# Attention pass of a graph kernel: one softmax reference per group of eight edge tiles and node block, sums rescaled once per group

## Chip, cores and metric

One core of a Trainium2 chip runs the whole program as one launch. The metric is the device time of one execution in microseconds (us); smaller is better. PE is TensorE, DVE is VectorE, ACT is ScalarE, POOL is GpSimd, SP is SyncE.

## What is computed

Four graph layers run one after the other over 3125 nodes with 256 features and 53125 edges sorted by destination. The change is in the third, an attention layer with 8 heads of 32 channels:

```python
h = (x @ W).reshape(n, HEADS, C)
a_src = jnp.sum(h * att_src[None], axis=-1)
a_dst = jnp.sum(h * att_dst[None], axis=-1)
e = a_src[src] + a_dst[dst]
e = jnp.where(e > 0, e, NEG_SLOPE * e)
emax = jax.ops.segment_max(e, dst, num_segments=n)
ex = jnp.exp(e - emax[dst])
denom = jax.ops.segment_sum(ex, dst, num_segments=n)
alpha = ex / denom[dst]
out = jax.ops.segment_sum(h[src] * alpha[:, :, None], dst, num_segments=n)
```

The softmax reference emax may be any number that is the same for all edges of one node and head, as long as no exponential overflows or vanishes; a running maximum is enough if earlier sums are rescaled when it rises.

## The kernel before

Nodes lie in 25 blocks of 128. Edges lie in 440 tiles of 128, padded so that a tile belongs to one block; `win` holds the block of every tile. A group is U = 8 tiles, so there are NG = 55 groups. The attention pass (the block named e2, lines 1265 to 1596) treats group g in three steps: at step g its rows of `tab2` (256 features and 8 scores) are gathered and the maxima per edge run begin, at step g+1 the references and exponents are made, at step g+2 the messages are summed. The three tasks for three groups are interleaved in slots u = 0 to 7 of one step, in the order in which each engine's code is written; every engine takes its instructions in that order. The steps run in a loop of three groups per turn (`over_groups`), with buffers that rotate over three groups.

- POOL gathers one tile per instruction (L1340) as soon as the product of the tile 24 before is done.
- ACT builds the one-hot matrices `oh2` (L1371, L1374), keeps turned copies of them (L1356), makes the exponentials (L1360 for the scales `rr`, L1378 for the weights), copies the turned scores (L1367), the maxima turned back (L1382) and per tile the own scores of its block (L1388, L1389) and the last reference of each block (L1395, into `fin`).
- DVE copies the destinations per head (`destinations`, L1426), scans the scores for maxima of edge runs (`running`, L1434 to L1437, slot 4), makes the references of all eight tiles and their scales (`beginnings`, L1445 to L1447, slot 0; `shifts`, L1454 to L1469, slot 1), the exponents (`exponents`, L1479 to L1482, slot 5), and per tile a message (L1415), the block's sum times the scale (`scaled`, L1408 and L1410, into `tmp`) and the sum of that and the product (`add`, L1421).
- PE makes per tile a 264-column product (L1536), a product that brings the maxima to node order (L1541), one that spreads references over edges (L1547) and a transposition of the one-hot matrix (L1553), and per group four small transpositions (L1575, L1576, L1584, L1585). One product of fp32 stands in the trace as two matmul records.

After the pass the block named p2 (L1612 on) divides, normalizes and adds; it needs `fin`. Well before it, in the block named n1 (L890 on), SP stores the destinations of all tiles to `dl_d` (L906) ahead of the 25 stores of `tab1`.

## Time and profile before

| | |
|---|---|
| three runs | 3414.73 us median, 3408.66 to 3417.95 |
| the profiled execution | 3415.7 us, its span 3413.9 us |
| granted TensorE clock, mean over the span | 0.804 of full speed |
| busy over the span | PE 84%, DVE 64%, POOL 50%, ACT 25% |
| attention pass | first instruction at 1692.2 us, the block after it starts at 2587.9 us |

A share over the whole span is a mean over four layers with different limits. What matters here is the stretch from 1692 to 2589 us, 26% of the time; a step of it takes about 15.8 us.

### The profile page before, as it was taken

What the parts mean: (1) busy time and instruction counts of PE and PEld (TensorE: products, weight loads), DVE (VectorE), ACT (ScalarE), POOL (GpSimd) and SP (SyncE); (2) the same over time, 40 slices, a digit from 0 to 9 for tenths busy, and PEclk for the clock granted to TensorE, in tenths of its full rate; (3) what the DMA queues carried; (4) which work ended last, traced back from release to release, by engine and by line L of the source; (5) the groups of instructions that cost most, each with busy time, mean ns of one, the idle gap of its engine ahead of it and who ended that gap; (6) DMA issues with size and microseconds to landing.
All of it is one profiled execution on the core that took longest, in us unless ns stands there. A gap on an engine that the chain in (4) does not pass through costs nothing. (4 is left out here: it accounts for less than half of the span.)

```text
span 3413.9 us, 60231 instructions
## 1 busy us (share of the span) xinstructions
PE 2872.8 (84%) x11908; PEld 1908.2 (56%) x11909; DVE 2183.5 (64%) x5572; ACT 867.1 (25%) x2961; POOL 1693.8 (50%) x1770
## 2 busy tenths in 40 slices
PE   4779999996799999999689888898882489798885
PEld 2469999982344444446467677776771234343344
DVE  6667777765555555555578888888888432323257
ACT  2410000004400000001265656556552100000025
POOL 0047777760266666662155555554540377777700
PEclk9889999998999999999866766667665565656588
DMA  3157777772266666664122222222220333333411
GB/s 109 46 150 215 214 214 215 213 187 100 99 202 197 198 197 198 196 197 119 61 76 68 68 70 70 67 68 70 67 60 5 96 105 105 105 105 105 101 21 37
DMA packets 217335, 409.33 MB, mean 120 GB/s; under 512 B 95818, under 2 KB 117500, under 8 KB 217050
## 3 DMA queue, kind: packets, MB, share of 16 engines
q0 software_dynamic: 112640, 347.94, 35.4%
q1 hardware_dynamic: 103605, 59.11, 6.1%
q8 instruction: 95, 1.56, 0.2%
q14 instruction: 65, 0.53, 0.0%
q10 hardware_dynamic: 930, 0.18, 0.0%
HBM read 379.57 MB, written 27.52 MB: 119 GB/s over the span
## 5 line engine op out<-in xcount | busy, mean ns | idle before, releaser
L733 POOL DMA_INDIRECT edges<-tab,edges x880 | 833.4, 947 | 677.9 <-POOLq L897 160.0
L733 POOL DMA_INDIRECT acc<-tab,edges x440 | 416.1, 946 | 337.3 <-DVE edges L811 204.0
L1744 PE MATMUL ps<-edges,oh 128*128 128x256 f32 x880 | 477.0, 661 | 82.8 <-issue 34.3
L1730 DVE TENSOR_SCALAR oh<-iota_n,edges 128x128 f32<-128x128 f32 x440 | 161.3, 368 | 399.2 <-PE ps L1744 387.8
L825 DVE SCALAR_TENSOR_TENSOR big<-ps,edges 128x512 f32<-128x512 f32 x440 | 328.4, 749 | 130.3 <-PE ps L850 121.3
L1744 PEld LDWEIGHTS ps<-edges,oh 128*128 128x128 f32 x880 | 211.2, 293 | 348.8 <-issue 347.7
L848 PEld LDWEIGHTS ps<-acc,big 128*128 128x128 f32 x2640 | 365.5, 192 | 22.7
L848 PE MATMUL ps<-acc,big 128*128 128x128 f32 x2640 | 367.1, 276 | 0.0
L846 PE MATMUL ps<-acc,big 128*128 128x256 f32 x880 | 300.7, 424 | 25.0 <-DVE big L825 14.5
L1096 PE MATMUL ps<-big,acc 128*128 x880 | 263.3, 381 | 2.3 <-DVE acc L1063 2.3
L1541 PEld LDWEIGHTS ps<-stage,big 128*128 128x128 f32 x880 | 214.3, 324 | 90.2 <-ACT stage L1382 66.3
L1078 DVE TENSOR_TENSOR turned<-ps,edges 128x512 f32<-128x512 f32 x220 | 152.1, 691 | 158.2 <-PE ps L1096 158.2
L1340 POOL DMA_INDIRECT edges<-tab,edges x152 | 150.9, 993 | 188.4 <-PE ps L1536 134.1
L1421 DVE TENSOR_TENSOR acc<-tmp,ps 128x264 f32 x440 | 188.2, 428 | 74.4 <-PE ps L1536 57.0
L1541 PE MATMUL ps<-stage,big 128*128 128x16 f32 x880 | 192.9, 350 | 43.7 <-ACT stage L1382 43.7
L1096 PEld LDWEIGHTS ps<-big,acc 128*128 128x128 bf16 x880 | 86.2, 98 | 253.8 <-issue 253.7
L1104 PE MATMUL ps<-turned,oh 128*128 128x512 f32 x440 | 225.2, 593 | 0.0
L1078 DVE TENSOR_TENSOR stage<-ps,edges 128x512 f32<-128x512 f32 x220 | 152.1, 691 | 114.1 <-PE ps L1096 113.4
L1104 PE MATMUL ps<-stage,oh 128*128 128x512 f32 x440 | 224.6, 592 | 0.0
L1340 POOL DMA_INDIRECT acc<-tab,edges x144 | 144.7, 1005 | 138.0 <-PE ps L1536 125.4
L1340 POOL DMA_INDIRECT big<-tab,edges x144 | 141.6, 983 | 136.2 <-PE ps L1536 121.9
L1408 DVE TENSOR_TENSOR tmp<-acc,rr 128x256 f32<-128x256 f32 x440 | 184.4, 419 | 13.8 <-issue 10.6
(291 smaller groups left out, 4790.3 us busy)
## 6 DMA issues: line engine op xcount, KB each, us to landing
edges<-tab,edges POOLq DMA_INDIRECT x1032, 3.3
acc<-dl_d SPq DMA_DIRECT2D x55, 256.0 KB, 4.3
tab<-edges SPq DMA_DIRECT2D x48, 256.0 KB, 2.0
acc<-tab,edges POOLq DMA_INDIRECT x584, 3.7
edges<-rec_d SPq DMA_DIRECT2D x440, 4.0 KB
tab<-big SPq DMA_DIRECT2D x24, 132.0 KB
x_d<-xs SPq DMA_DIRECT2D x1, 3072.0 KB
tab<-big SPq DMA_DIRECT2D x3, 1024.0 KB
```

The costliest lines, as they stand in the source:

```text
L733: pool.indirect_dma_start(rows_at[:, u, 0:width], None, table, bass.IndirectOffsetOnAxis(reci[:, n, SRC:SRC + 1], 0)).then_inc(s_g[u], 16)
L825: dve.scalar_tensor_tensor(ohc[:, n % KD, :, :], iota_four, rec[:, n, DST:DST + 1], rec[:, n, COEF:COEF + 4].rearrange("p (c o) -> p c o", ...
L846: mm(to, k[:, 0, :], rows8[:, 1:8:2, :], start=False, stop=True, skip_group_check=True)
L848: mm(to[:, m:4:3 - m, :], k[:, 1 + m, :], rows8[:, 0:3 + 2 * m:2 + 2 * m, :], start=False, stop=True, skip_group_check=True)
L1078: dve.tensor_tensor(hidden_rows[n % 4], ps[:, SLOTS + n % XB, :], ring[:, n % U, :], ALU.max).then_inc(s_za, 1)
L1096: last = nc.tensor.matmul(ps[:, SLOTS + n % XB, :], oht1[:, b, P * (n % U):P * (n % U + 1)], one(part[:, bass.ds(ws[n], 1), :]), start=(k ...
L1104: nc.tensor.matmul(one(ps[:, in_slot(pe, ws[m], 1), :]), oh[:, m % U, :], hidden_rows[m % 4], start=False, stop=True, skip_group_check=Tru ...
L1340: pool.indirect_dma_start(ring2[b][:, u, :], None, tab2, bass.IndirectOffsetOnAxis(reci[:, n, SRC:SRC + 1], 0)).then_inc(s_g2[b], 16)
L1408: dve.tensor_tensor(tmp[:, 0:D].rearrange("p (h c) -> p h c", c=CH), a[:, 0:D].rearrange("p (h c) -> p h c", c=CH), r8.to_broadcast([P, HE ...
L1421: dve.tensor_tensor(a, tmp[:, :], ps[:, 6 + u % 2, 0:GQ], ALU.add).then_inc(s_acc, 1)
L1541: last = nc.tensor.matmul(ps[:, 4, 16 * u:16 * u + 16], oh2[b][:, u, :], fl[:, 16 * u:16 * u + 16], start=True, stop=True)
L1744: nc.tensor.matmul(one(ps[:, at, 0:D]), oh[:, u, :], ring[:, u, 0:D], start=False, stop=True, skip_group_check=True).then_inc(s_q, 1)
```

## The change

One reference is now used for all tiles of a group that belong to the same block: the scan over the eight tiles of a group is followed by a second scan over the same row, backwards, which gives each tile the largest value of its block's stretch in the group. So a block's sum needs a new scale only where a group begins in the middle of a block: `rescale` multiplies the sum of the group's first block once (L1403 and L1404 of the new file), and `add` adds the product to the sum in place. The reference of every tile is kept in `shifts_all`, one copy per group; `fin` is filled from it in p2 with 25 copies at tile numbers that are read into registers. The destinations per head are not copied and turned any more: n1 stores them eight times over to `dl8_d`, and SP loads one 64 x 128 piece per group. The one-hot matrices are built at the beginning of ACT's step. All loops over groups are written out. PE has three banks for products instead of two, and takes the products that bring the maxima in two lots of four instead of lots of three, three and two.

```diff
-                def scaled(m, b, u):
-                    wait_at_least(dve, s_acc, m)
-                    r = rr[:, b, HEADS * u:HEADS * (u + 1)]
-                    r8 = r.rearrange("p (h o) -> p h o", o=1)
-                    a = one(acc[:, bass.ds(state["w"][u], 1), 0:GQ])
-                    dve.tensor_tensor(tmp[:, 0:D].rearrange("p (h c) -> p h c", c=CH), a[:, 0:D].rearrange("p (h c) -> p h c", c=CH),
-                                      r8.to_broadcast([P, HEADS, CH]), ALU.mult)
-                    dve.tensor_tensor(tmp[:, D:GQ], a[:, D:GQ], r, ALU.mult).then_inc(s_sc, 1)
+                def rescale(k):
+                    dve.wait_ge(s_r, k)
+                    wait_at_least(dve, s_acc, k * U)
+                    a = one(acc2[:, bass.ds(ws[0], 1), 0:GQ])
+                    dve.tensor_tensor(by_head(a[:, 0:D]), by_head(a[:, 0:D]), over_heads(rr[:, k % 2, :]), ALU.mult)
+                    dve.tensor_tensor(a[:, D:GQ], a[:, D:GQ], rr[:, k % 2, :], ALU.mult).then_inc(s_sc, 1)
...
-                    dve.tensor_tensor(a, tmp[:, :], ps[:, 6 + u % 2, 0:GQ], ALU.add).then_inc(s_acc, 1)
+                    dve.tensor_tensor(a, a, ps[:, n % QB, 0:GQ], ALU.add).then_inc(s_acc, 1)
...
-                    ch.put(dve.tensor_copy(run0[:, :, 1:], kb.rearrange("p (o u) -> p o u", o=1).to_broadcast([P, HEADS, U])))
                     ch.put(dve.tensor_copy(m9[:, b, :, 0:1], m9[:, (b - 1) % B3, :, U:U + 1]))
-                    ch.put(dve.tensor_copy(sa[:, b, 0, 0:HEADS], sa[:, (b - 1) % B3, U, 0:HEADS]))
...
+                    ch.link(dve.tensor_tensor_scan(mf, resets[:, RW * k:RW * (k + 1)], mf, -BIG, ALU.add, ALU.max))
+                    back = reversed_order(mf, RW)
+                    ch.link(dve.tensor_tensor_scan(back, reversed_order(resets[:, RW * k + 1:RW * (k + 1) + 1], RW), back,
+                                                   -BIG, ALU.add, ALU.max))
...
-                    ch.link(dve.tensor_tensor(r, s9[:, 0:U, 0:HEADS], s9[:, 1:, 0:HEADS], ALU.subtract))
-                    ch.link(dve.tensor_scalar(r, r, 0.0, None, ALU.min))
-                    dve.tensor_tensor(r, r, kball[:, bass.ds(k * U, U)].rearrange("p (u o) -> p u o", o=1).to_broadcast([P, U, HEADS]),
-                                      ALU.add).then_inc(s_sh, 1)
+                    dve.scalar_tensor_tensor(rr[:, k % 2, :], sa[:, c, 2, U - 1, :], kball[:, U * k:U * k + 1], sa[:, b, 2, 0, :],
+                                             ALU.add, ALU.subtract).then_inc(s_sh, 1)
...
-                            act.activation(sself[:, u, :], one(h2[:, bass.ds(v[u], 1), D:D + HEADS]), ACT.Copy)
-                            last = act.activation(sa[:, b, u + 1, HEADS:], one(h2[:, bass.ds(v[u], 1), D + HEADS:GA]), ACT.Copy)
+                            last = act.activation(sa[:, b, 0:2, u, :],
+                                                  one(h2[:, bass.ds(v[u], 1), D:GA]).rearrange("p (s h) -> p s h", s=2), ACT.Copy)
...
-                            act.activation(one(fin[:, bass.ds(v[u], 1), :]), sa[:, bk, u + 1, 0:HEADS], ACT.Copy).then_inc(s_fin, 1)
+                        act.activation(shifts_all[:, U * k:U * (k + 1), :], sa[:, bk, 2, :, :], ACT.Copy).then_inc(s_fin, 1)
...
+                for h in range(HEADS):
+                    sp.dma_start(dl8_d.rearrange("(t q h) e -> q t h e", q=QT, h=HEADS)[:, :, h, :],
+                                 dstT.rearrange("q (t e) -> q t e", t=4)).then_inc(s_d8, 16)
...
+                for a in range(0, NW, 5):
+                    last = nc.values_load_multi_w_load_instructions(ends[0:1, a:a + 5], engines=ACT_ONLY, min_val=1, max_val=NT)[1]
+                    for w in range(a, a + 5):
+                        end = bass.ds(last[w - a] - 1, 1) if w < NW - 1 else slice(NT - 1, NT)
+                        act.activation(fin[:, w:w + 1, :], shifts_all[:, end, :], ACT.Copy).then_inc(s_f, 1)
```

On DVE, slot 0 and slot 1 of a step of the loop stood so before, from a product's sum on (ISA and REGISTER_ALU rows set addresses and wait values):

```order
L1408 ISA
L1408 TENSOR_TENSOR tmp<-acc,rr 128x256
L1410 ISA
L1410 TENSOR_TENSOR tmp<-acc,rr 128x8
L1418 REGISTER_ALU
L1421 TENSOR_TENSOR acc<-tmp,ps 128x264
L1415 TENSOR_TENSOR acc<-acc 128x256
L1408 ISA
L1408 TENSOR_TENSOR tmp<-acc,rr 128x256
L1410 ISA
L1410 TENSOR_TENSOR tmp<-acc,rr 128x8
```

Now the same two slots hold no multiplication of the sum:

```order
L1414 ISA
L1414 TENSOR_TENSOR acc<-acc,ps 128x264
L1419 TENSOR_TENSOR big<-big 128x256
L1414 ISA
L1414 TENSOR_TENSOR acc<-acc,ps 128x264
L1419 TENSOR_TENSOR big<-big 128x256
```

Two instructions of three or four per tile are gone there, and one addition and one message are left.

On PE the first half of a step stood so before (L1541 maxima, L1553 transpositions, L1547 references):

```order
L1536 MATMUL ps<-acc,big 128x264
L1541 MATMUL ps<-stage,big 128x16 x2
L1553 MATMUL ps<-ident,big 128x128 x4
L1536 MATMUL ps<-acc,big 128x264
L1553 MATMUL ps<-ident,big 128x128 x4
L1536 MATMUL ps<-acc,big 128x264
L1547 MATMUL ps<-sa,ohk 128x16 x3
L1536 MATMUL ps<-acc,big 128x264
L1575 MATMUL ps<-ident,wts 64x128
L1576 MATMUL ps<-ident,stage 64x128
```

Now, from the last slot of the step before on, with the maxima as L1507, the product as L1531, the transpositions as L1519, the references as L1513 and the turned scores as L1547:

```order
L1507 MATMUL ps<-stage,big 128x16 x8
L1531 MATMUL ps<-acc,big 128x264
L1519 MATMUL ps<-ident,big 128x128 x4
L1531 MATMUL ps<-acc,big 128x264
L1519 MATMUL ps<-ident,big 128x128 x4
L1531 MATMUL ps<-acc,big 128x264
L1513 MATMUL ps<-sa,ohk 128x16 x4
L1531 MATMUL ps<-acc,big 128x264
L1513 MATMUL ps<-sa,ohk 128x16 x4
L1547 MATMUL ps<-ident,wts 64x128
```

All eight maxima now stand in one row between the last product of a step and the first of the next; the order of products and transpositions behind them is the same, and one small transposition is gone.

## Rows read from the trace of the kernel before

**Rows 1.** Stretches: length, busy time by engine, granted clock, DMA share, GB/s.

```profile
1717.20:2568.90 851.70, 748.25 (x3226) 611.53 (x3225) 734.37 (x2839) 508.09 (x2161) 418.67 (x421) 0.68 0.25 67
2519.70:2536.46 16.76, 16.76 (x61) 13.88 (x60) 13.69 (x54) 9.46 (x41) 8.74 (x9) 0.50 0.31 63
2299.60:2315.27 15.67, 13.28 (x61) 10.95 (x60) 13.53 (x54) 9.36 (x41) 7.05 (x7) 0.71 0.25 69
2800.00:3000.00 200.00, 172.16 (x320) 76.06 (x319) 58.62 (x160) 7.74 (x18) 151.47 (x160) 0.58 0.36 104
```

**Rows 2.** Instructions of L1360: count, durations in ns, first and last start.

```profile
L1360 ACT ACTIVATE rr<-rr x55: 247/248/258, 1717.2 to 2568.9; 128x64 f32<-128x64 f32 x55
```

**Rows 3.** Groups of the pass, 1717.2 to 2568.9 us: count, busy, mean ns, idle before.

```profile
L1421 DVE TENSOR_TENSOR acc<-tmp,ps 128x264 f32 x426 | 182.2, 428 | 73.1 <-PE ps L1536 57.0 <-issue 0.2
L1408 DVE TENSOR_TENSOR tmp<-acc,rr 128x256 f32<-128x256 f32 x426 | 178.5, 419 | 13.6 <-issue 10.6
```

**Rows 4.** PE in order of time, lower clock level: start, length, idle before in brackets.

```profile
2523.31 1.23 PE L1536 MATMUL ps<-big 128*128 128x264 f32 x2
2524.33 1.30 PE L1547 MATMUL ps<-sa,ohk 128*128 128x16 f32 x6
2525.47 1.23 PE L1536 MATMUL ps<-big 128*128 128x264 f32 x2
...
2533.11 1.09 PE L1553 MATMUL ps<-ident,big 128*128 128x128 f32 x4
2533.99 1.09 PE L1536 MATMUL ps<-edges,big 128*128 128x264 f32 x2
```

**Rows 5.** PE in order of time, upper clock level, and the fall after it.

```profile
2301.56 0.69 PE L1536 MATMUL ps<-edges,big 128*128 128x264 f32 x2
2302.09 0.74 PE L1547 MATMUL ps<-sa,ohk 128*128 128x16 f32 x6
2302.68 0.71 PE L1536 MATMUL ps<-edges,big 128*128 128x264 f32 x2
...
2306.72 1.46 PE L1541 MATMUL ps<-stage,big 128*128 128x16 f32 x6 [1.03 <-ACT stage L1382]
```

**Rows 6.** DVE in order of time: a tile's cadence.

```profile
2219.28 0.43 DVE L1421 TENSOR_TENSOR acc<-tmp,ps 128x264 f32 x1
...
2219.97 0.42 DVE L1408 TENSOR_TENSOR tmp<-acc,rr 128x256 f32<-128x256 f32 x1
...
2220.57 0.43 DVE L1421 TENSOR_TENSOR acc<-tmp,ps 128x264 f32 x1
```

**Rows 7.** DVE: running, exponents, beginnings and shifts, and what follows the first two.

```profile
2207.18 0.28 DVE L1434 TENSOR_TENSOR stage<-stage 64x127 f32<-64x127 f32 x1
...
2208.40 0.41 DVE L1421 TENSOR_TENSOR acc<-tmp,ps 128x264 f32 x1
...
2209.49 0.21 DVE L1479 TENSOR_TENSOR ex<-ps,wts 128x64 f32<-128x64 f32 x1
...
2210.41 0.43 DVE L1421 TENSOR_TENSOR acc<-tmp,ps 128x264 f32 x1
...
2215.29 0.19 DVE L1426 COPY stage<-edges 128x64 f32 x1
...
2217.58 0.31 DVE L1459 TENSOR_TENSOR_SCAN m<-run,m 128x72 f32<-128x72 f32 x1
...
2218.63 0.22 DVE L1467 TENSOR_TENSOR rr<-sa 128x64 f32<-128x64 f32 x1
```

**Rows 8.** The pass's start: DVE idle until the first scan.

```profile
1706.17 0.28 DVE L1434 TENSOR_TENSOR stage<-stage 64x127 f32<-64x127 f32 x1 [12.03 <-ACT stage L1367]
```

**Rows 9.** Issues on SP's queue in n1: start, time, count.

```profile
778.39 2.59 SPq L906 DMA_DIRECT2D dl_d<-oh  x1
795.91 109.23 SPq L223 DMA_DIRECT2D tab<-edges  x24
```

**Rows 10.** ACT: eight small copies at register addresses.

```profile
2213.83 2.53 ACT L1395 ACTIVATE fin<-sa 128x8 f32 x8 [0.49 <-issue]
```

More of the change, by code:

```diff
@@ L913, in _ @@
                 sp.wait_ge(s_w, 64)
+                sp.wait_ge(s_d8, 16 * HEADS)
                 sp.wait_ge(s_xd, 32)
@@ L1296, in gnn_kernel @@
-        ex = sb("ex", [P, TH])
-        rr = sb("rr", [P, B3, TH])
-        tmp = sb("tmp", [P, GQ])
-        (s_dx, s_oh, s_as, s_t1, s_t1k, s_ch, s_fl, s_t2, s_t2k, s_mm, s_ch2, s_self, s_sh, s_r,
-         s_t4, s_t4k, s_x, s_ex, s_p, s_msg, s_sc, s_q, s_acc, s_set, s_kb, s_fin, s_sq) = sems(
-            "e2", "dst_by_head", "onehots", "scores", "turned", "turned_kept", "chain", "last",
+        aT, rst, lst, run = (small[0:TH, k * P:(k + 1) * P] for k in range(4))
+        fl = small[:, 4 * P:4 * P + 2 * TH]
@@ new lines, in gnn_kernel @@
+        big_id = small[0:TH, 5 * P:5 * P + TH]
+        dT = small[0:TH, 6 * P:6 * P + P].bitcast(BF16).rearrange("p (b n) -> p b n", b=2)
+        mt = sb("mt", [P, HEADS, U])
+        sa = sb("sa", [P, B3, 3, U, HEADS])
+        ex = sb("ex", [P, TH])
+        rr = sb("rr", [P, 2, HEADS])
+        (s_oh, s_t1, s_t1k, s_ch, s_fl, s_t2, s_t2k, s_mm, s_ch2, s_self, s_sh, s_r, s_t4,
+         s_t4k, s_x, s_ex, s_p, s_msg, s_sc, s_q, s_acc, s_set, s_kb, s_fin, s_sq, s_in, s_as) = sems(
+            "e2", "onehots", "turned", "turned_kept", "chain", "last",
@@ L1347, in _ @@
                 act.wait_ge(s_set, 4)
-                def step(g, b, cnt):
-                    k, bk = g - 1, (b - 1) % B3
-                    if has_b(g):
+                for g in range(NG + 1):
+                    k, b, bk = g - 1, g % B3, (g - 1) % B3
+                    if g < NG:
+                        wait_at_least(act, s_q, (g - 2) * U)
+                        for u in range(U):
+                            last = act.activation(oh2[b][:, u, :], iota_n[:, :], ACT.Square, bias=local(g * U + u), scale=-1.0)
+                        last.then_inc(s_sq, 1)
+                    if k >= 0:
                         for h in range(2):
@@ L1366, in step @@
                         wait_at_least(act, s_fl, g)
[L1367 to L1379 removed]
+                        act.activation(aT, ps[0:TH, 4, 0:P], ACT.Copy).then_inc(s_t1k, 1)
                         act.wait_ge(s_t2, g + 1)
@@ new lines, in _ @@
+                dve.wait_ge(s_set, 5 + HEADS)
+                for g in range(NG + 2):
+                    k, j = g - 1, g - 2
+                    if j >= 0:
+                        ws = windows_of_group(j)
+                    for u in range(U):
+                        if u == 0 and j >= 1:
+                            rescale(j)
+                        if u == 1 and 0 <= k < NG:
+                            shifts(k)
+                        if u == 4 and g < NG:
+                            running(g)
+                        if u == 5 and 0 <= k < NG:
+                            exponents(k)
+                        if j >= 0:
+                            add(j * U + u)
+                        if j >= 0 and u + 2 < U:
+                            message(j * U + u + 2)
+                        if 0 <= k < NG and u + 2 >= U:
+                            dve.wait_ge(s_p, k + 1)
+                            message(k * U + u + 2 - U)
```

365 lines of the change are left out of this document (155 added, 210 removed).

## Prediction

> **What bounds the kernel now.** I read the stretches first. In the attention pass (from 1692 to 2588 us, a quarter of the time) the scales' exponential, one per group, starts 55 times between 1717.2 and 2568.9 us [rows 2]: 851.7 / 54 = 15.77 us per group. In that stretch DVE is busy 734 of 852 us and PE 748 [rows 1], so neither is simply the limit. Single groups tell more. One group took 16.76 us with PE busy all 16.76 us of it and the granted clock at 0.50, that is, at the lower of its two levels (1.2 GHz) throughout. Another took 15.67 us at a mean clock of 0.71, with PE busy only 13.28 us [rows 1]. So at the lower level PE alone sets the step; where the upper level (2.4 GHz) is granted for a part of the step, PE waits, and DVE sets it.
>
> The waits say the same. DVE's additions waited 57.0 us for PE's products [rows 3], 1.1 us per group, and PE, after a fast stretch, waited 1.03 us for the maxima that ACT hands over [rows 5]. What a level is worth is read from like pieces: three references took 2302.68 - 2302.09 = 0.59 us at the upper level [rows 5], 1.14 us at the lower one [rows 4]; a product 0.53 against 1.02.
>
> How DVE fills a step: a tile (addition, message, two multiplications) has a cadence of 2220.57 - 2219.28 = 1.29 us [rows 6], so eight tiles take 10.3 of the 15.67. The other 5.4 us are running (2208.40 - 2207.18 = 1.22), exponents (2210.41 - 2209.49 = 0.92) [rows 7], copies, shifts and 13.6 / 54 = 0.25 us of idle time ahead of the scaling [rows 3].
>
> **The change on DVE.** The scaling of the sum goes from every tile: 2220.57 - 2219.97 = 0.60 us [rows 6], 4.8 per group. It comes back once per group: 0.60. Of four small copies one stays, and a copy of 64 columns is 0.19 us long [rows 7], half of it beside its neighbour: -0.28 (bounds 0 and -0.57). Shifts lose three operations, 2219.28 - 2218.63 = 0.65 [rows 6, 7], and gain a scan over the same 72 elements, 0.31 + 0.03 of chain gap, and one operation on 8 elements, about 0.19. I price the backward scan like the forward one; no row shows a negative step, and its bounds are 0.31 and twice that, 17 us more in all if the upper holds. The new sum is 15.67 - 4.8 + 0.6 - 0.28 - 0.65 + 0.53 = 11.1 us. That is what DVE would allow.
>
> **The change on PE.** One small transposition goes; four larger ones take 0.88 us at the lower level [rows 4], so 0.22. PE's step at the lower level is then 16.76 - 0.22 = 16.5 us, and at the upper one, by 0.53 / 1.02, about 8.6. Hence the gain is not DVE's 4.6 us in every group: where PE is at the lower level it now is the limit.
>
> **A group, walked through.** Zero is the first product; five blocks follow without a wait, each 0.88 [rows 4] (product, turn, product, turn, product), and end at 4.4. DVE adds the first product at 1.1, does the shifts (some 2.4 us) from 1.8 to 4.2. If the upper level comes now, as it does at this place today (the references are the first fast ones), four references take 0.79, a product 0.53, four more 0.79, the turned scores 0.1: 6.6. ACT's copy and the rest of the scan end at 7.9; addition and a message 8.6, product to 9.1, exponents to 9.5, addition and message 10.2, last product 10.75. Then come the eight maxima in a row: at the upper level 8 x 0.197 = 1.6, which gives a step of 12.3; at the lower 8 x 0.38 = 3.0 and a slower last product, 14.3. Today's pattern has the upper level for 6 to 7 us after the five blocks (0.71 is two fifths of 15.67 us). From 4.4 that ends at about 11, between the two cases, and I take the middle, 13.3.
>
> The mean of 15.77 lies between 15.6 and the 16.76 of a wholly slow group: (15.77 - 15.6) / 1.16, about one group in six is wholly slow. I keep that share: (5 x 13.3 + 16.5) / 6 = 13.8 us per group. The saving is 54 x (15.77 - 13.8) = 106 us.
>
> **The rest.** The last two steps, outside the 54, sum 16 tiles on DVE; the last 8 stand alone and save 8 x 0.60 = 5 us. In the new prologue DVE has one large fill and eight copies of 440 elements, by 0.428 us for 264 columns [rows 3] at most 6.4 + 5.7 us; DVE waits 12.03 us there today for the first gathers [rows 8]. Nothing, at most 1 us; without that cover it would cost 12. ACT's merged copies and the copy of references take work from an engine that is busy 9.4 of 15.7 us [rows 1], so they give nothing. In p2 the 25 copies into `fin` stand on the path: eight such copies took 2.53 us [rows 10], 25 up to 7.9, and five register loads at 0.49 another 2.5; at least 25 x 0.1. I take +5. In n1 SP issues eight stores more: 2.59 us each [rows 9], 21 us, ahead of the first table store, which would leave at about 802 instead of 795.9. Behind it are 24 stores that wait for work anyway, with two buffers between. 0 to 6 us, I take +2. SP's loads of one piece per group run two groups ahead of DVE's scan and cost nothing; were they late, a landing time of a few us per group would stand open. POOL gathers 160 tiles in 200 us in the last layer [rows 1], 1.25 us each: 10.0 us per group, below 12.3, so gathers do not bind; the last one of a group leaves at the step's end and its scores are wanted 6 us later.
>
> Sum: 3415.7 - 106 - 5 + 5 + 2 = 3312 us against the profiled execution's own time, which lies 1 us above the median of the runs shown. I predict 3312.
>
> Written-out loops: DVE's idle time for issue ahead of the scaling, where the loop turns and registers are loaded, is 10.6 us in all [rows 3], and at most this could go. The Trainium skill ("Runtime: NRT & Kernel Launch", Instruction fetch mechanics) says that a taken branch breaks the sequential fetch and can stall an engine, which kernels avoid by unrolling; by the page the sum would be up to 10 us lower, by the row most of it is the register load, which stays. I take none.
>
> **Rivals.** (a) The upper level holds through the whole step, because PE has shorter waits. Step 12.3, saving 54 x 3.47 = 187: 3231. For it: PE's idle time per group, 15.67 - 13.28 = 2.4 us today [rows 1], shrinks. Against: PE at the upper level needs 8.6 of 12.3 us and still waits. The Trainium skill ("TensorE: Matmul & The Clock Gate", Part 1) says that the throttled state is the default and sustained activity releases it; that would give this rival's time, and no row of this pass shows the level held for a whole group.
>
> (b) Slower: the clock stays at the lower level. PE's waits on the shifts and on the scan come closer together, so that every fast stretch ends before it has gained time. Then each group takes 16.5 us: +39 + 2 = 3457. In the last layer PE is busy 172 of 200 us and yet granted 0.58 [rows 1], so a high busy share does not keep the level. It decides once fewer than (16.5 - 15.77) / (16.5 - 13.3) = 0.23 of the groups get fast time. Against it: the five dense blocks are unchanged. The Trainium skill (the same page, HAM oscillation) describes a kernel whose waits throttle it again in every iteration; by that rule this rival's time would come out.
>
> (c) The chain through the engines eats half: shifts, scale exponential, now the one-hot operation, copy of scores, turning, scan. By the walk it has 0.5 us to spare; if it makes the mixed group 1 us longer, 14.3, the mean is 14.7 and the sum 3415.7 - 59 + 2 = 3359. For it speaks that each of these engines takes its instructions strictly in order; against it that ACT is idle 6.3 of 15.67 us [rows 1].
>
> (d) It does not do what it says: the scaling of sums is hidden already behind PE, as in the slow group, and 15.5 us remain: 3403. Against it: DVE waits for products only 1.1 us per group [rows 3].
>
> **Chances.** Forecast (13 to 14.3 us per group) 0.47; (a) 0.22; (c) 0.18; (d) 0.06; (b) 0.07. Anything within 0.3% (10 us) cannot be told from no change, since the three runs themselves span 9 us. Faster by more 0.86, within 0.05, slower 0.09. The range goes from (a) to beyond (c): 3225 to 3385; the likeliest case alone spans 3285 to 3350.
>
> **What will show it.** L1403 stands 54 times instead of 440; DVE busy time per group falls from 13.5 to about 9.5 us; the step falls to 12.3 to 14.3 us where the clock is mixed and to 16.5 where it reads 0.50; PE's busy share of the pass rises from 88% to over 92%; POOL's gathers keep waiting for products. The prediction is wrong if the mean clock of the pass leaves 0.62 to 0.80, if the backward scan or the in-place addition takes over 0.6 us, or if p2's copies or n1's stores open a gap of over 10 us.

## The result, and the profile after

The changed kernel is slower: 3466.31 us median of four runs (3434.15 to 3470.43) against 3414.89 us for the kernel before in the same session, ratio 1.013 [1.007, 1.020] (the 95% interval in brackets; it is made from all runs of both kernels, so it is not exactly the quotient of the medians). The loss is small, but its interval lies wholly above 1. The forecast was 3312 us (3225 to 3385). The profiled execution took 3469.8 us with a span of 3467.9 us; its granted clock over the span was 0.765, before 0.804. Of all executions in this document one, the profiled one of the experiment e3 (3386.9 us), counted as slow and is left out of its ratio.

The place is seen in the page: busy tenths in 40 slices, and the granted clock in tenths.

```profile
PE   4779999978899999998799999999992278787885
DVE  6767777764555555556566666666666532323258
PEclk9889999989999999999665555555555565656588
```

The attention pass is about slices 21 to 30. PE is busy in nine tenths or more of each slice there and its clock is granted near half speed; DVE, which the change relieves, is busy six tenths.

The stretches of the pass (length, busy time of PE, PEld, DVE, ACT, POOL, granted clock, DMA share, GB/s): first 53 steps, then one step of the common kind, then two of the few others.

```profile
1720.90:2611.40 890.50, 881.46 (x3181) 716.02 (x3180) 549.96 (x1856) 363.38 (x1317) 393.10 (x414) 0.52 0.24 65
2402.40:2419.45 17.05, 17.05 (x61) 13.85 (x62) 10.37 (x35) 6.90 (x25) 7.58 (x8) 0.50 0.24 66
2174.20:2187.00 12.80, 11.04 (x61) 8.85 (x61) 10.33 (x36) 6.96 (x26) 7.78 (x9) 0.87 0.32 88
2187.00:2201.80 14.80, 13.34 (x60) 10.94 (x60) 10.25 (x36) 6.93 (x26) 7.71 (x8) 0.70 0.27 75
```

Between the starts of the scales' exponential there are now 53 steps:

```profile
L1360 ACT ACTIVATE rr<-rr x54: 208/209/211, 1720.9 to 2611.4; 128x8 f32<-128x8 f32 x54
```

So a step takes 890.5 / 53 = 16.80 us; before it was 15.77 [rows 2]. DVE's work in it fell from 734.37 / 54 = 13.6 us [rows 1] to 549.96 / 53 = 10.4, as intended. PE's busy share rose to 99%, the granted clock fell from 0.68 to 0.52. Of the 53 steps 47 lie wholly at 0.50 and nearly all of them are 17.05 us long, one like the other. Of the six with some fast time five take 12.8 to 14.9 us; the sixth touches it only briefly and takes 17.1.

Where DVE's saved time went, by its groups in that stretch (count, busy, mean ns, idle before):

```profile
L1414 DVE TENSOR_TENSOR acc<-acc,ps 128x264 f32 x425 | 181.2, 426 | 273.0 <-PE ps L1531 271.9 <-issue 1.0
L1403 DVE TENSOR_TENSOR acc<-acc,rr 128x256 f32 x53 | 22.6, 425 | 6.4 <-issue 0.5
L1429 DVE TENSOR_TENSOR_SCAN stage<-stage 64x128 f32<-64x128 f32 x53 | 22.1, 416 | 39.1 <-ACT stage L1370 38.9
L1446 DVE TENSOR_TENSOR_SCAN m<-acc,m 128x72 f32<-128x72 f32 x53 | 16.3, 308 | 1.8
L1448 DVE TENSOR_TENSOR_SCAN m<-acc,m 128x72 f32<-128x72 f32 x53 | 16.3, 307 | 1.8
```

The wait of the additions for PE's products, 57.0 us before [rows 3], is 271.9 us. The engine was relieved and waits for the other one.

PE in order of time in one slow step, from its first product to the next step's (start, length, count):

```profile
2402.40 1.23 PE L1531 MATMUL ps<-big 128*128 128x264 f32 x2
2403.42 1.06 PE L1519 MATMUL ps<-ident,big 128*128 128x128 f32 x4
...
2406.95 1.86 PE L1513 MATMUL ps<-sa,ohk 128*128 128x16 f32 x8
2408.65 1.23 PE L1531 MATMUL ps<-big 128*128 128x264 f32 x2
2409.67 1.73 PE L1513 MATMUL ps<-sa,ohk 128*128 128x16 f32 x8
2411.23 0.40 PE L1547 MATMUL ps<-ident,wts 128*64 128x128 f32 x1
2411.43 1.97 PE L1531 MATMUL ps<-big 128*128 128x264 f32 x4
2413.33 0.37 PE L1551 MATMUL ps<-ident,stage 64*128 64x64 f32 x1
2413.49 0.63 PE L1552 MATMUL ps<-stage 64*128 64x64 f32 x2
2414.05 2.34 PE L1531 MATMUL ps<-big 128*128 128x264 f32 x4
2416.18 3.44 PE L1507 MATMUL ps<-stage,big 128*128 128x16 f32 x16
2419.45 1.23 PE L1531 MATMUL ps<-edges,big 128*128 128x264 f32 x2
```

There is no idle time in it. Five dense blocks (product, turn, product, turn, product) from 2402.40 are followed by references that take 1.70 and 1.56 us, not the 0.79 of the forecast's walk: the upper level does not come behind the blocks. At the end all eight maxima take 3.27 us.

Two smaller places, p2 and n1. In p2 ACT fills `fin` five copies at a time, and the subtraction on DVE waits:

```profile
2634.32 0.71 ACT L1590 ACTIVATE fin<-acc 128x8 f32 x5 [2.21 <-issue]
2637.54 0.71 ACT L1590 ACTIVATE fin<-acc 128x8 f32 x5 [2.50 <-issue]
...
2643.59 0.37 DVE L1605 TENSOR_TENSOR sm<-sm,fin 128x200 f32<-128x200 f32 x1 [13.42 <-ACT fin L1590]
```

In n1 SP's queue holds these issues:

```profile
772.00 2.62 SPq L907 DMA_DIRECT2D dl_d<-oh  x1
774.66 7.71 SPq L909 DMA_DIRECT2D dl_d<-oh  x8
789.08 7.74 SPq L224 DMA_DIRECT2D tab<-edges  x3
```

The balance: the span grew by 54.0 us. The pass, from its first instruction to p2's first on DVE, went from 895.7 (1692.2 to 2587.9) to 944.1 us (1685.3 to 2629.4), +48.4; p2 +13.4; everything ahead of the pass was 6.9 us shorter in this execution, and what is left, 0.9 us, lies behind p2's gap.

### The profile page after: what moved, and what is told of

Same layout as the page of the kernel before. It is cut to its first block and busy times, and to the rows that moved or that the text cites. A ratio compares the mean times of both kernels' runs of the same rounds, so it can differ in the third digit from the quotient of the medians.

```text
span 3467.9 us, 54679 instructions
## 1 busy us (share of the span) xinstructions
PE 2995.2 (86%) x11908; PEld 2013.4 (58%) x11909; DVE 2009.0 (58%) x4586; ACT 731.9 (21%) x2159; POOL 1673.6 (48%) x1770
## 5 line engine op out<-in xcount | busy, mean ns | idle before, releaser
L734 POOL DMA_INDIRECT acc<-tab,edges x440 | 416.2, 946 | 330.8 <-DVE edges L812 196.5
L1708 PE MATMUL ps<-edges,oh 128*128 128x256 f32 x880 | 462.9, 644 | 95.7 <-issue 34.2
L1414 DVE TENSOR_TENSOR acc<-acc,ps 128x264 f32 x440 | 187.6, 426 | 281.0 <-PE ps L1531 279.8
L1513 PEld LDWEIGHTS ps<-sa,ohk 128*128 128x128 f32 x880 | 197.3, 319 | 43.2 <-DVE rr L1454 32.8
L1330 POOL DMA_INDIRECT acc<-tab,edges x144 | 136.8, 950 | 156.6 <-PE ps L1531 143.5
L1507 PEld LDWEIGHTS ps<-stage,big 128*128 128x128 f32 x880 | 198.2, 330 | 11.6 <-ACT stage L1373 1.1
L1513 PE MATMUL ps<-sa,ohk 128*128 128x16 f32 x880 | 190.1, 357 | 2.0 <-DVE rr L1454 1.2
```

What stands on the lines that cost most here:

```text
L734: pool.indirect_dma_start(rows_at[:, u, 0:width], None, table, bass.IndirectOffsetOnAxis(reci[:, n, SRC:SRC + 1], 0)).then_inc(s_g[u], 16)
L1330: pool.indirect_dma_start(ring2[g % B3][:, u, :], None, tab2, bass.IndirectOffsetOnAxis(reci[:, n, SRC:SRC + 1], 0)).then_inc(s_g2[g % B3] ...
L1414: dve.tensor_tensor(a, a, ps[:, n % QB, 0:GQ], ALU.add).then_inc(s_acc, 1)
L1507: last = nc.tensor.matmul(ps[:, 5, 16 * u:16 * u + 16], oh2[k % B3][:, u, :], fl[:, 16 * u:16 * u + 16], start=True, stop=True)
L1513: last = nc.tensor.matmul(ps[:, 6, 16 * u:16 * u + 16].rearrange("p (s h) -> p s h", s=2), oht[:, P * u:P * (u + 1)], sa[:, k % B3, 1:3, u ...
L1708: nc.tensor.matmul(one(ps[:, at, 0:D]), oh[:, u, :], ring[:, u, 0:D], start=False, stop=True, skip_group_check=True).then_inc(s_q, 1)
```

## Experiments

Question: what keeps the clock low? **Theory A**, as the runs went on: PE's own sequence in a step, its order and its length, decides whether the upper level is granted. **Theory B**: DVE, now shorter, no longer makes the waits that went with the mixed steps. A third one: it is chance of phase, and any other length would do. Step lengths in this section are taken between starts of the scales' exponential in each trace, as above, and come from one profiled execution per kernel (that of e3 lay some 28 us above its median, those of e7 and e11 some 30 and 18 below; executions of one kernel differ too, those of the changed kernel by 36 us, with clocks over the span of 0.761 to 0.786, and those of e11 by 44). Each ratio is to the kernel before in the same session. One table for all, with the mean step in us and the granted clock of these steps:

```
kernel                       median us  ratio [95%]               step   clock  steps at 0.50 / mixed / 1.00
before                       3414.9     1                         15.77  0.68   3 / 51 / 0
after                        3466.3     1.013  [1.007, 1.020]     16.80  0.52   47 / 6 / 0
e1  PE's old order           3308.1     0.9685 [0.9662, 0.9708]   13.75  0.72   2 / 37 / 14
e10 old places of maxima     3313.5     0.9688 [0.9670, 0.9706]   13.82  0.73   1 / 28 / 24
e11 old lots of references   3381.2     0.9908 [0.9879, 0.9937]   14.58  0.70   12 / 32 / 9
e6  one lot of maxima moved  3431.4     1.0030 [0.9997, 1.0063]   15.95  0.58   33 / 16 / 4
e2  more work on DVE         3467.2     1.0147 [1.0125, 1.0169]   16.67  0.64   14 / 39 / 0
e3  `lst` turned             3359.3     0.9811 [0.9769, 0.9853]   15.19  0.65   20 / 31 / 2
e4  two zero products        3324.8     0.9733 [0.9694, 0.9772]   14.09  0.80   2 / 43 / 8
e5  ten zero products        3307.5     0.9670 [0.9653, 0.9687]   13.65  0.86   0 / 32 / 21
e7  before, no scaling       3410.0     0.9976 [0.9960, 0.9991]   15.19  0.63   11 / 40 / 3
e8  e1, early fin, scores    3300.7     0.9650 [0.9612, 0.9688]   13.75  0.71   4 / 38 / 11
e9  e8, six zero products    3286.2     0.9613 [0.9600, 0.9626]   13.46  0.77   0 / 25 / 28
e12 e1, early fin, thirteen  3239.2     0.9469 [0.9451, 0.9486]   12.59  0.89   0 / 11 / 42
e13 before, thirteen         3416.7     1.0012 [1.0003, 1.0021]   15.86  0.74   0 / 54 / 0
e14 as e12, with twenty      3201.3     0.9384 [0.9367, 0.9401]   11.88  0.98   0 / 2 / 51
```

**e1, PE's old order.** Everything else is the changed kernel.

```diff
-                        if u == 0 and 0 <= k < NG:
-                            maxima(k, range(4, U)).then_inc(s_mm, 1)
...
+                        if u == 0 and 0 <= k < NG:
+                            maxima(k, range(6, U)).then_inc(s_mm, 1)
...
-                            expand(k, range(0, 4))
+                            expand(k, range(0, 3))
...
+                                expand(k, range(3, 5))
+                        elif u == 4 and 0 <= k < NG:
+                            expand(k, range(5, U)).then_inc(s_x, 1)
...
-                            maxima(g, range(0, 4))
+                            maxima(g, range(0, 3))
+                        elif u == 7 and g < NG:
+                            maxima(g, range(3, 6))
```

> The changed kernel with PE's old order inside a step: maxima in lots of two (behind the first product), three and three (last two slots), references in lots of three, two and three; everything else as changed. Theory A (in the changed kernel PE works without a pause at the lower clock level, 17.05 us per group, because in its new order, with eight maxima in one row, the upper level is not granted; the order decides): the upper level comes back in most groups, mean clock of the pass 0.65 or more, steps of 13 to 15 us, time 3330 to 3390 us. Theory B (the level is lost because DVE no longer holds PE up, so that PE's stream repeats itself without a pause in every step, whatever its order): the clock of the pass stays at 0.50 to 0.55, steps near 17 us, time 3450 to 3475.

Measured 3308.1 us, 158 us below the changed kernel. The pass:

```profile
1723.60:2452.30 728.70, 684.88 (x3180) 562.63 (x3180) 553.18 (x1856) 357.52 (x1318) 400.08 (x414) 0.72 0.31 79
```

DVE's work is the same (553.2 against 550.0 us), PE has the same matmuls (3180), and yet PE is busy 197 us less. What differs is the clock. In the step below it rises with the second turn (L1519): the product ahead of it takes 2217.92 - 2217.04 = 0.88 us, the turn itself 2218.36 - 2217.92 = 0.44.

```profile
2216.16 1.09 PE L1519 MATMUL ps<-ident,big 128*128 128x128 f32 x4
2217.04 1.04 PE L1529 MATMUL ps<-edges,big 128*128 128x264 f32 x2
2217.92 0.60 PE L1519 MATMUL ps<-ident,big 128*128 128x128 f32 x4
2218.36 0.61 PE L1529 MATMUL ps<-edges,big 128*128 128x264 f32 x2
2219.25 0.81 PE L1513 MATMUL ps<-sa,ohk 128*128 128x16 f32 x6 [0.29 <-issue]
```

**e10 and e11, the two halves of the order.** e10 has only the maxima in their old places (in the diff above all lines with `maxima` and their conditions), e11 only the references in their old lots:

```diff
-                            expand(k, range(0, 4))
+                            expand(k, range(0, 3))
...
-                                expand(k, range(4, U)).then_inc(s_x, 1)
...
+                                expand(k, range(3, 5))
+                        elif u == 4 and 0 <= k < NG:
+                            expand(k, range(5, U)).then_inc(s_x, 1)
```

> The changed kernel with only the maxima in their old places (three behind the seventh product, three behind the eighth, two behind the next group's first); the references stay four and four. If the eight maxima in a row are what keeps PE at the lower level in the changed kernel, this alone gives nearly all of the 158 us that the whole old order gave: 3300 to 3330 us, no group of 17.05 us at 0.50. If the references' lots (three, two, three against four and four) are what matters, it stays near the changed kernel: 3430 to 3470 us. If both matter, it lies between, with a part of the groups at 0.50.

> The changed kernel with only the references in their old lots (three, two and three, the last behind the fifth product); the eight maxima stay in a row. Mirror of the run before it: if the maxima in a row are the cause, this stays at 3430 to 3470 us with most groups near 17 us at 0.50; if the references are, it falls to 3300 to 3330 us; if any change of the step's make-up breaks the repeating pattern, both of these runs are clearly faster than the changed kernel, by 50 us or more.

The maxima alone bring 153 of the 158 us; the references alone bring 85. So the maxima are the main cause, but not the only cure: e11 still has the eight in a row, and in it the steps fall to 0.50 in groups of three and six.

**e6, the second lot of four maxima behind the next step's first product.**

```diff
-                        if u == 0 and 0 <= k < NG:
-                            maxima(k, range(4, U)).then_inc(s_mm, 1)
                         if j >= 0:
...
+                        if u == 0 and 0 <= k < NG:
+                            maxima(k, range(4, U)).then_inc(s_mm, 1)
```

> The changed kernel with one move alone: the second lot of four maxima stands behind the first product of a step again instead of ahead of it, lots of four kept everywhere. If the row of eight maxima between two products is what keeps the upper level away, this move is enough: mixed clock in nearly all groups, mean clock 0.65 or more, time 3310 to 3370. If it is the small lots elsewhere (last two slots, references), it stays near 17 us per group and over 3440 us.

Measured 3431.4: 35 us won at the median (its runs span 3411.8 to 3440.8, and the fastest of the changed kernel, 3434.2, lies among them), 33 steps still at 0.50. Parting the row of eight is not enough by itself.

**e2, work put back on DVE.** Per tile, ahead of the addition, two multiplications whose result nobody reads:

```diff
+                    dve.tensor_tensor(by_head(tmp[:, 0:D]), by_head(turned[:, 0, 0:D]), over_heads(ones[:, 0:HEADS]), ALU.mult)
+                    dve.tensor_tensor(tmp[:, D:GQ], turned[:, 0, D:GQ], ones[:, 0:HEADS], ALU.mult)
```

> The changed kernel with DVE's old load put back as work without use: per tile one multiplication of 256 and one of 8 columns from a tile that nobody needs into a scratch tile. If DVE's relief were worth anything at the lower level, this would cost 440 x 0.6 = 264 us. Theory A (PE is the limit at the lower level, DVE waits 5 us per group): the time is that of the changed kernel within 15 us, 3450 to 3480, PE's clock at 0.50 to 0.55. Theory B (the missing DVE load is what keeps the upper level away): groups with a mixed clock come back as before the change, steps of about 15.8, time 3400 to 3430.

DVE has 707.1 - 550.0 = 157 us more to do, and the kernel takes no longer: 3467.2 against 3466.3. So in sum DVE's relief is worth nothing in the changed kernel as it stands. But the equal times hide two changes that cancel: the 14 steps at 0.50 became longer, 17.8 us against 17.05, and mixed steps came back, 39 of 53, as theory B says, at 16.3 us each.

**e3, another length.** `lst` is turned by a transposition again, 0.35 us less on PE per step.

```diff
-                            nc.tensor.matmul(ps[:, 4, P + TH:P + 2 * TH], lst, big_id, start=True, stop=True).then_inc(s_t2, 1)
+                            nc.tensor.transpose(ps[:, 4, P + TH:P + 2 * TH], lst, ident[0:TH, 0:TH]).then_inc(s_t2, 1)
```

> The changed kernel with the marks of last edges turned by a transposition again instead of by a product with a large diagonal (PE work per group 0.35 us less at the lower level; DVE's first operation of the references multiplies and adds in one again, same length). Theory A: 0.35 us per group less where the clock stays low, so 3466 - 19 = 3447, with the mean clock of the pass at 0.50 to 0.55. Rival (the lower level holds only because this step of 17.05 us repeats in a fixed phase against the chip's clock decisions, and any other length breaks it): mixed clock in most groups, time under 3400.

Measured 3359.3, 107 us won. PE's 0.35 us can give 53 x 0.35 = 19 us; the rest goes with the clock. Its profile is of the longest of its four executions, and in it 20 steps, three at the start and seventeen in a row, are again about 17.05 us long at 0.50, although PE has less to do: then it waits a little for a message (0.17 us in one such step). That a kernel moves in and out of such rows of steps is seen in e11 and e6 as well, so it does not rest on this execution.

**e4 and e5, dense work instead of waits.** Small products of bf16 zeros, 248 columns wide, go into columns of a product's bank that nothing reads, ahead of PE's wait for the message: two ahead of product 1 (e4), two each ahead of products 1, 4, 5, 7 and 8 (e5).

```diff
+        FILL = {0: 2, 3: 2, 4: 2, 6: 2, 7: 2}
...
-                            pe.wait_ge(s_msg, n + 1)
                             wait_at_least(pe, s_acc, n + 1 - QB)
+                            for _ in range(FILL.get(u, 0)):
+                                nc.tensor.matmul(ps[:, n % QB, GQ:HID], zerob[:, 0:P], zerob[:, 0:1].to_broadcast([P, HID - GQ]),
+                                                 start=True, stop=True)
+                            pe.wait_ge(s_msg, n + 1)
```

> The changed kernel with two matmuls of zeros more per group on PE (bf16, 248 columns each, into the unused part of the bank of the first product), 0.4 us of work at the lower level, behind the maxima and ahead of the first product. If PE's work is all that counts, the step grows to 17.5 us and the time to 3466 + 22 = 3488. If the granted level depends on how closely PE's long matmuls follow each other there, the upper level comes in each group, steps of 13 to 15 us, time 3310 to 3390 with a mean clock of the pass of 0.65 or more.

> The changed kernel, PE's order as changed, with ten matmuls of zeros per group (bf16, 248 columns each): two ahead of the products of slots 0, 3, 4, 6 and 7, 2.1 us of work per group at the lower level and 1.1 at the upper. Theory (the upper level is granted and kept where PE's long matmuls follow closely): every group at or near the upper level, mean clock of the pass above 0.9, steps of 12 to 13.5 us, time 3270 to 3330. Rival (two were already enough, more is only load): steps over 14.5 us, time over 3350.

Two of them brought 142 us, ten 159 us, with PE's order as changed. More work on the engine that bounds the pass made it faster. With ten the clock reached 0.86, not the 0.9 of the expectation.

**e7, DVE's relief alone, in the kernel before.** The scaling of the sums is left out, so the sums are not rescaled.

```diff
-                    dve.tensor_tensor(tmp[:, 0:D].rearrange("p (h c) -> p h c", c=CH), a[:, 0:D].rearrange("p (h c) -> p h c", c=CH),
-                                      r8.to_broadcast([P, HEADS, CH]), ALU.mult)
-                    dve.tensor_tensor(tmp[:, D:GQ], a[:, D:GQ], r, ALU.mult).then_inc(s_sc, 1)
...
-                    dve.tensor_tensor(a, tmp[:, :], ps[:, 6 + u % 2, 0:GQ], ALU.add).then_inc(s_acc, 1)
+                    dve.tensor_tensor(a, a, ps[:, 6 + u % 2, 0:GQ], ALU.add).then_inc(s_acc, 1)
```

> The kernel before with the scaling of the sums left out (L1408 and L1410 gone, the product is added to the sum in place; this leaves the rescaling out of the computation), all else as before: DVE's relief alone, with PE's and ACT's old order. 0.6 us per tile less on DVE. Theory (DVE's relief is worth what the walk gave as long as PE's order grants the upper level): steps of 13.5 to 14.5 us on average, 54 x 1.3 to 2.3 us saved, 3290 to 3345 us. Rival (relief of DVE by itself brings the groups to the lower level): 3400 or more, mean clock of the pass under 0.6.

3410.0, a gain of 0.24%: of 8 x 0.6 = 4.8 us per step almost nothing arrives. In its profiled execution the additions waited so, and the steps ran at 0.63 of the clock:

```profile
L1417 DVE TENSOR_TENSOR acc<-acc,ps 128x264 f32 x426 | 182.5, 428 | 194.1 <-PE ps L1532 186.8
```

PE's order is the old one here, and the clock still fell from 0.68, as theory B would have it. So the order alone is no warrant. The three steps of it that were wholly at the upper level took 11.9 to 12.7 us, where the kernel before has none and its shortest mixed step is 13.0: this fits a relief of DVE that shows when the level is there. e1 has the same order of PE and reached 0.72; it differs from e7 by the rest of the change (three banks, ACT's order, the loads per head, the written-out loops), and which of these parts brings the clock from 0.63 to 0.72, and the time from 3410 to 3308 us, was not tested.

**e13, the counter-test.** The kernel before with thirteen zero products per step (three ahead of the wait for the shifts, ten as in e5).

> The kernel before the change, with thirteen small zero products per group on PE in the same places as in the run with the old order and thirteen (three ahead of the wait for the shifts, two each ahead of products 1, 4, 5, 7 and 8); nothing else differs from the kernel before. Theory A (both kernels are held back by the level that PE is granted, and the change takes 4 to 5 us of DVE work from each group that only shows once the level is up): the granted clock of the pass rises from 0.68 to 0.85 or more, and the step comes down from 15.8 us only to what DVE's 13.5 us of work and its waits allow, 14.5 to 15.0: 3345 to 3380 us, still 100 us above the changed kernel with the same thirteen. Theory C (the zero products alone are what made the fast variants fast and the change on DVE is worth nothing): 12.6 us per group here too, about 3245 us.

The clock rose to 0.74, and the time stayed: 3416.7. Both theories in the expectation gave a gain, and there was none. The reading is in two rows, the pass and the additions:

```profile
1710.55:2566.77 856.22, 758.84 (x3920) 620.50 (x3919) 735.88 (x2838) 507.49 (x2160) 423.06 (x421) 0.74 0.26 67
L1422 DVE TENSOR_TENSOR acc<-tmp,ps 128x264 f32 x426 | 182.1, 428 | 75.8 <-PE ps L1540 57.1 <-issue 0.2
```

The additions' wait for products is 57.1 us, as before (57.0 [rows 3]), and DVE's work is 735.9 / 54 = 13.6 us. PE in turn waited 53.7 us for the maxima that ACT hands over and 36.7 us for DVE's scan, each about once per step. My reading is that with this work on DVE a faster PE has little to give. It is not fully shown: the clock came short of the 0.85 of the expectation, and no step was wholly at the upper level.

**e8, e9, e12 and e14, towards a faster version.** e8 is e1 with the 25 copies of `fin` at the end of ACT's part of the pass and the scores copied ahead of the second one-hot operation. e9 adds six zero products to e8, three ahead of the wait for the shifts and one each ahead of products 1, 7 and 8. e12 is e1 with the early `fin` and e13's thirteen zero products; e14 raises them to twenty, above all behind the third product. The cut shows the early `fin` of e8 to e14 against the changed kernel, and the zero products of e14 against e12.

```diff
+                act.wait_ge(s_fin, NG)
+                for a in range(0, NW, 5):
...
-                dve.wait_ge(s_f, NW)
...
-        FILL = {0: 2, 3: 2, 4: 2, 6: 2, 7: 2}
+        FILL = {0: 2, 2: 2, 3: 3, 4: 3, 5: 3, 6: 2, 7: 2}
...
                             for _ in range(3):
                                 nc.tensor.matmul(ps[:, (n + 1) % QB, GQ:HID], zerob[:, 0:P], zerob[:, 0:1].to_broadcast([P, HID - GQ]),
                                                  start=True, stop=True)
                         if u == 2 and 0 <= k < NG:
                             pe.wait_ge(s_sh, k + 1)
```

> The first experiment's kernel (PE's old order) with two more edits: the 25 copies into fin and their register loads stand at the end of ACT's part of the attention pass, beside DVE's last sums, instead of in p2; and ACT copies the scores ahead of the second one-hot operation instead of behind it. If p2's register loads stand on the path with their whole 13 us, 3308 - 13 = 3295; if the copy of scores is on the chain that holds fast groups at 11.5 us, up to 1 us less in some 20 fast groups, 3275 to 3290. If neither, 3300 to 3310.

> The changed kernel with PE's old order of small lots, the 25 copies of the last references moved to the end of ACT's part of the pass, the copy of the scores put ahead of the second one-hot operation, and six small zero products per group on PE: three ahead of PE's wait for the shifts and one each ahead of products 1, 7 and 8 of a group. The zero products write a part of PSUM that is cleared by the next real product's bank use and nothing else reads. Theory A (what decides is whether PE gets the upper level of the clock, and this hangs on what PE itself does in a step): more dense work where PE waits lifts the granted clock of the pass from 0.71 to 0.80 or more, and the mean step falls from 13.75 us (the kernel with the old order) to 12.5 to 13.2: 3255 to 3290 us. Theory B (order alone was what mattered, the clock of the pass stays near 0.71, the zero products only add to PE's load): 13.8 to 14.2 us per group, 3300 to 3325 us.

> The changed kernel with PE's old order, the last references copied early, and thirteen small zero products per group: three ahead of the wait for the shifts and two each ahead of products 1, 4, 5, 7 and 8. Theory A: the upper level is granted for nearly the whole pass (0.90 or more), and the step comes down to what DVE and the chain allow, 11.9 to 12.6 us: 3215 to 3260 us. Theory B: the zero products cost more than the clock gives: at a clock near 0.8 some 13.5 us and more, 3290 us or above.

> The kernel of the run with the old order, the early last references and thirteen zero products per group, now with twenty (three ahead of the wait for the shifts; two ahead of products 1, 3, 7 and 8, three ahead of products 4, 5 and 6). There the upper level was lost in about one group in five, each time in the stretch of references and small matmuls behind the third product, and such a group took 16.2 instead of 11.6 us. Theory A: with more dense work in that stretch the level is kept, every group takes 11.6 to 11.9 us, clock of the pass 0.97 or more: 3185 to 3205 us. Theory B: the zero products now delay the chain there; the step becomes 12.5 us or more, or the fall still comes: 3235 us or above.

e8's median is 7.5 us below e1's, less than the 13.4 of p2's gap. The gap is gone, but 3.45 us of it have come back ahead of p2, where DVE waits for the end of the block, and so, as far as the order of time tells, for ACT's last copies:

```profile
2469.49 0.37 DVE L1608 TENSOR_TENSOR sm<-big 128x200 f32<-128x200 f32 x1 [3.45 <-PEq L1322]
2469.89 0.37 DVE L1609 SCALAR_TENSOR_TENSOR sm<-sm 128x200 f32<-128x200 f32 x1
2470.29 0.37 DVE L1610 TENSOR_TENSOR sm<-sm,fin 128x200 f32<-128x200 f32 x1
```

The early scores gave nothing that shows. e9 took 3286.2 us; its clock of 0.77 and its step of 13.46 us came short of what theory A wanted (0.80, 12.5 to 13.2). e12 and e14 fell inside the times of their theory A, e12 with a clock of 0.89 where 0.90 was expected. e14 beats both kernels: 3201.3 us, 6.2% below the kernel before. Its pass:

```profile
1724.97:2354.84 629.87, 584.53 (x4244) 490.96 (x4242) 546.67 (x1855) 352.85 (x1318) 415.32 (x414) 0.98 0.36 92
2100.00:2111.60 11.60, 10.76 (x81) 9.05 (x80) 10.27 (x36) 6.66 (x27) 8.05 (x9) 1.00 0.36 97
```

It has 4244 - 3181 = 1063 matmuls more than the changed kernel, and PE is busy 881.5 - 584.5 = 297 us less. With e13 this makes a comparison of four kernels: thirteen zero products in the kernel before give 0 us; in the changed kernel with the old order they and the early `fin` give 69 us (e1 to e12). And the change with the old order gives 107 us without zero products (kernel before to e1) and, with the early `fin`, 177 with them (e13 to e12). So the zero products pay only on top of the change, and the change, which with its new order lost 51 us, pays once PE gets the upper level.

On the two theories: in the changed kernel PE's own sequence decides, since order alone (e1, e10) or zeros alone (e4, e5) bring 142 to 159 us while DVE's work stays. Theory B has a part in it: DVE's load moved the share of fast time too (e2, e7), though the time moved by 0.24% at most in either.

## Why the prediction was wrong

**What was right.** PE at the lower level sets the step: it is busy 17.05 of 17.05 us there. That DVE sets it where the upper level comes is borne out by e13, as far as that goes. DVE's work per step fell, though to 10.4 us and not to the 9.5 of the prediction's signs, the in-place addition is 426 ns and the backward scan 307 (forward 308), well under the 0.6 at which the prediction set its alarm. The new prologue was covered: its last copies end at 1695.1, and DVE still waits for the first scan, 2.98 us where it was 12.03 [rows 8]:

```profile
1690.86 4.24 DVE L1479 COPY acc<-big 128x440 f32<-128x440 f32 x8
...
1698.64 0.42 DVE L1429 TENSOR_TENSOR_SCAN stage<-stage 64x128 f32<-64x128 f32 x1 [2.98 <-ACT stage L1370]
```

A mixed step was walked at 13.3 us; five of the six mixed steps of the trace are 12.8 to 14.9. The floor of rival (a), 12.3 us with the upper level held, is 12.5 to 12.7 in e5, and 11.6 with the old order (e14).

**The step that failed** is in the walk: "If the upper level comes now, as it does at this place today", carried on as "Today's pattern has the upper level for 6 to 7 us after the five blocks", with one step in six wholly slow. It was 47 in 53. (Even in the kernel before it was not one in six but 3 in 54: the share was worked out from two mean lengths, and with 15.67 us, the row's own, in place of 15.6 it would have been one in eleven.) The argument against rival (b), "the five dense blocks are unchanged", was true of the code and did not decide: what follows and precedes them had changed, maxima in one row of eight and references in two of four, and with them the length of the step. e1 shows it from the other side: with the old order restored the mean step is 13.75 us, the forecast's 13.8, and the time 3308 us, the forecast's 3312. That agreement is in part luck: p2 took 13.4 instead of 5 us, and the mean is made of other steps than forecast, 14 wholly at the upper level of about 11.5 us, 2 wholly slow, and mixed ones up to 16.5. What holds is that the sum priced a kernel in which the upper level still comes in nearly every step, and in the changed one it did not.

Two of the prediction's own signs of being wrong came: the mean clock of the pass left 0.62 to 0.80 (0.52), and p2's copies opened a gap of over 10 us (13.42).

**Rival (b)** came true in its time and its level; it stood at 0.07 and gave 3457. Its mechanism did not: PE's waits did not move closer together and end the fast stretches, in the slow step PE has no wait at all. Its sum was short by two terms: the slow step is 17.05 us, not 16.5, and p2. The step's difference is small matmuls. L1552 brings `lst` by a product and takes 2414.05 - 2413.49 = 0.56 us, where a transposition like L1551 takes 0.16. And the 16 maxima and references take (1.70 + 1.56 + 3.27) / 16 = 0.41 each, against 1.14 / 3 = 0.38 [rows 4]. The two account for the 0.55 and somewhat more.

Its bracket was also too kind. The prediction let a slow step cost 16.5 against 13.3 and asked how many there are; it had no way to ask whether the pattern is stable. The trace after shows 47 steps of nearly one length at 0.50, in long rows, and e6 and e11 drop into such rows and leave them. That a step which repeats itself exactly goes on missing the level once it has missed it would explain these rows; it is a guess that no run here tests. What releases the level stays open: the runs show only that PE's order and added zero products change it.

The Trainium skill ("TensorE: Matmul & The Clock Gate", HAM oscillation) describes a kernel that is throttled again in each iteration because of waits. The slow steps here differ from it: PE has no wait in them (17.05 of 17.05 us busy), and the upper level does not come at all. The Trainium skill (the same page, Part 1) says that activity releases the throttle. The measured busy times do not order the kernels so: the changed kernel was granted 0.52 with PE busy 99% of the stretch, e14 0.98 with PE busy 584.5 / 629.9 = 93%.

**Rivals (c), (d) and (a).** (d) was the scaling hidden behind PE. It is what e7 measures, 0.24%, for the kernel before at the clock it then gets; the argument against it, 1.1 us of waiting per group, held only as long as DVE was long. (c) is seen in part: DVE's scan waits for the copy of the turned scores, 38.9 / 53 = 0.7 us per step, which is not what ends it. (a) is what e12 and e14 make of it.

**The rest of the sum.** p2: 13.42 us instead of +5, outside the bounds of 2.5 to 10.4. Twenty-five copies took 5 x 0.71 = 3.6 us, under their bound; the five lots of register loads cost 1.6 to 2.5 us each between them, where the prediction had priced five at 0.49, the idle time ahead of one row of eight copies [rows 10]. n1: 0 instead of +2. The eight stores took 7.71 us, 0.96 each, not the 2.59 of the first alone [rows 9], and the first table store left at 789.08. The last steps gave 1 of their 5 us: from the last exponential to p2's first operation on DVE it is 18.0 us, before 19.1.

## What to carry to other kernels

Where the granted clock of a stretch is mixed, a change of TensorE's order can be a change of its clock, as it was here: price both patterns, mixed and wholly slow, and give the slow one real weight even when the dense part of the stretch is untouched. Before relieving another engine, look whether TensorE sets the step at the lower level; if it does, first make the clock come, by TensorE's order or with small dense matmuls ahead of its waits, and then take work off the other engine. Here the zero products alone gave nothing in the kernel before, the change with its new order lost 1.3%, the change with the old order gave 3.1%, and that with zero products and the early last references 6.2%. Register loads ahead of small copies belong off the path that sets the end.

## What was unexpected of the hardware

- TensorE without any idle time stayed at its lower level: 17.05 us long steps, wholly busy, clock 0.50, 47 times in 53.
- Two zero products of 248 columns per step raised the granted clock of the pass from 0.52 to 0.80 (e4), and twenty, with the old order, to 0.98 (e14), with 297 us less PE time for 1063 matmuls more.
- A scan with a negative step cost the same as the forward one, 307 against 308 ns for 128 x 72.
- Eight stores from one tile, issued in a row, took 0.96 us each; the first of the kind ahead of them 2.62.
